# A graph layer's routing stage: statistics and running counts in wide operations, placement by two exponentials, and the second norm of all eight graphs on ACT

**Profile.** One profiled execution on the slowest core, in us unless ns is written; L12 is line 12 of the kernel. 1 busy time (PEld: TensorE's weight loads), 2 busy tenths in 40 slices (PEclk: granted clock), 3 DMA queues, 4 the chain that ended last, 5 costly groups with the idle time before them and its releaser, 6 DMA issues.

```text
span 874.8 us, 19477 instructions
## 1 busy us (share of the span) xinstructions
PE 723.1 (83%) x4114; PEld 601.6 (69%) x4114; DVE 704.4 (81%) x2835; ACT 576.5 (66%) x1220; POOL 435.2 (50%) x447
## 2 busy tenths in 40 slices
PE   2887877787785460799999999999999999999990
PEld 1666766676675460588888888877888888888870
DVE  5689999999999890488888888877788878878870
ACT  2677767766775220577777777777777777777760
POOL 0004543453454613055655656666666657666663
PEclk9999999999997555799999999999999999999995
DMA  8612232421121286455674776788666556455320
GB/s 209 201 38 74 98 123 74 135 75 61 51 82 66 80 265 215 126 161 178 224 232 163 229 253 187 252 273 285 216 221 207 173 165 218 130 183 154 113 70 17
DMA packets 98785, 137.29 MB, mean 157 GB/s; under 512 B 11349, under 2 KB 79503, under 8 KB 98720
## 3 DMA queue, kind: packets, MB, share of 16 engines
q1 hardware_dynamic: 78944, 93.60, 34.6%
q0 software_dynamic: 18304, 42.39, 13.7%
q10 hardware_dynamic: 1472, 0.60, 0.3%
HBM read 53.19 MB, written 55.57 MB: 124 GB/s over the span
## 4 chain that ended last, share of the span: by engine, by line
PE 44%; issue 4%; SPq 4%; DMA 3%; POOL 3%; DVE 3%; ACT 1%; ACTq 0%; POOLq 0%; DVEq 0%
PE ps_l L1123 19%; PE ps_l L1135 18%; PE ps_x L1112 3%; PE ps_y L1144 3%; POOL out L1210 1%; SPq L1240 1%; DMA xs<-first_rows 1%; DVE hs L1192 1%; DMA second_rows<-xs 1%; SPq L1239 1%; POOL first_rows L111 1%; SPq L106 1%; DVE xs L1202 1%; DVE hs L1184 1%; DMA xs<-second_rows 1%
## 5 line engine op out<-in xcount | busy, mean ns | idle before, releaser
L1123 PE MATMUL ps_l<-xT,w1c 128*128 128x512 f32 x912 | 244.3, 403 | 2.1 <-DVE xT L1177 1.5
L111 POOL DMA_INDIRECT first_rows<-stage x128 | 126.3, 987 | 218.9 <-DVE stage L772 155.7
L1135 PE MATMUL ps_l<-hs,w2c 128*128 128x512 f32 x912 | 229.3, 400 | 0.0
L1192 DVE TENSOR_TENSOR hs<-hf,hs 128x512 fp32r<-128x512 f32 x304 | 211.0, 700 | 10.3 <-ACT hs L1164 2.2
L1216 POOL DMA_INDIRECT second_rows<-xs x152 | 152.7, 1005 | 121.2 <-DVE xs L1202 84.3
L1157 ACT ACTIVATE hf<-ps_l,bias 128x512 f32<-128x512 f32 x304 | 195.1, 689 | 21.8 <-DVE hs L1192 10.5
L1210 POOL DMA_INDIRECT out<-xs x152 | 154.2, 1015 | 87.8 <-DVE xs L1202 48.9
L1123 PEld LDWEIGHTS ps_l<-xT,w1c 128*128 128x128 f32 x912 | 166.9, 190 | 36.1 <-issue 2.9
L1135 PEld LDWEIGHTS ps_l<-hs,w2c 128*128 128x128 f32 x912 | 166.0, 189 | 32.6
L1184 DVE CAST hs<-hf 128x512 fp32r<-128x512 f32 x152 | 78.6, 517 | 76.7 <-ACT hf L1157 74.2
L1170 ACT ACTIVATE yT<-ps_l,bias 128x512 f32<-128x512 f32 x76 | 52.4, 690 | 99.9 <-PE ps_l L1135 99.9
(11 more groups left out here) (157 smaller groups left out, 999.2 us busy)
## 6 DMA issues: line engine op xcount, KB each, us to landing
xs<-first_rows SPq DMA_DIRECT2D x38, 520.0 KB, 4.0
xs<-second_rows SPq DMA_DIRECT2D x38, 516.0 KB, 3.9
w1c<-w1s SPq DMA_DIRECT2D x31, 512.0 KB
w2c<-w2s SPq DMA_DIRECT2D x31, 512.0 KB, 3.0
tok<-in_x SPq DMA_DIRECT2D x15, 512.0 KB, 5.0
first_rows<-zeros SPq DMA_DIRECT2D x8, 520.0 KB, 4.3
second_rows<-zeros SPq DMA_DIRECT2D x8, 516.0 KB, 5.7
second_rows<-xs POOLq DMA_INDIRECT x152
```

The lines of the kernel that those rows point to most:

```text
L111: nc.gpsimd.indirect_dma_start(out=firsts_dram, out_offset=bass.IndirectOffsetOnAxis(ap=stage[r][:, b, SLOT1:SLOT1 + 1].bitcast(I32), axis=0),
L1123: last = nc.tensor.matmul(ps_l1[c][:], w1c[r][:, a, c * P:(c + 1) * P], xT[r][:, b, :], start=(n == 0), stop=(n == 2))
L1135: last = nc.tensor.matmul(ps_l2[:], w2c[r][:, a, c * D:(c + 1) * D], hs[r][:, b, c, :], start=(c == 0 and n == 0), stop=(c == HC - 1 and n ...
L1192: nc.vector.tensor_tensor(hs[q % 2][:, 1, c, :], hf[c][:], hs[q % 2][:, 0, c, :].bitcast(F32), ALU.subtract).then_inc(low_ok, 1)
```

**Timings so far.**

| | us |
|---|---|
| median of 3 runs | 881.99 (879.57 to 884.93) |
| the profiled execution | 876.57, span 874.8 |
| busy: PE, DVE, ACT, POOL | 723.1, 704.4, 576.5, 435.2 |
| DVE busy in 200 to 250 us | 48.08 of 50.00 |
| PE, ACT busy there | 39.19, 36.06 |

**Computes.**

```python
def _layernorm(x, axis=-1, eps=1e-05):
    m = jnp.mean(x, axis=axis, keepdims=True)
    v = jnp.var(x, axis=axis, keepdims=True)
    return (x - m) / jnp.sqrt(v + eps)
...
    def _L0_gnn_ref(h, adj_matrix, W, a):
        Wh = jnp.einsum('bnf,fo->bno', h, W)
        a1, a2 = (a[:Fout, 0], a[Fout:, 0])
        s1 = Wh @ a1
        s2 = Wh @ a2
        e = s1[:, :, None] + s2[:, None, :]
        e = jnp.where(e >= 0, e, ALPHA * e)
        e = jnp.where(adj_matrix[None] == 0, -jnp.inf, e)
        attention = jax.nn.softmax(e, axis=-1)
        h_prime = jnp.einsum('bij,bjo->bio', attention, Wh)
        return h_prime

    def _L0_ffn_ref(x, Wr, br, ln_g, ln_b, W1, b1, W2, b2):
        ...
        logits = xt @ Wr + br
        probs = jax.nn.softmax(logits, axis=-1)
        top_p, top_idx = jax.lax.top_k(probs, TOP_K)
        weights = top_p / top_p.sum(axis=-1, keepdims=True)
        xn = (xt - mu) * jax.lax.rsqrt(var + LN_EPS)
        xe = xn[None, :, :] * ln_g[:, None, :] + ln_b[:, None, :]
        h = jax.nn.gelu(jnp.einsum('end,edh->enh', xe, W1) + b1[:, None, :], approximate=False)
        y = jnp.einsum('enh,ehd->end', h, W2) + b2[:, None, :]
        sel = jnp.take_along_axis(y_tok, top_idx[:, :, None], axis=1)
        out = (weights[:, :, None] * sel).sum(axis=1)
        return out.reshape(B, S, D)
    x = x + _L0_gnn_ref(_layernorm(x, axis=-1), adj, L0_gnn_W, L0_gnn_a)
    x = x + _L0_ffn_ref(_layernorm(x, axis=-1), ...)
```

**Patch.** Eight aggregations of moments for either norm are replaced by five operations on all eight graphs (and on both norms), which combine the two partial means and variances. The roots end in `root[r]` after three steps with no copy, and the shift is computed from the sum of the two means. ACT writes the second norm of all eight graphs. The running counts live in `base`, an accumulator in float32 that already holds the region's start; one more block of zeros in `hot` makes the rank product yield the group's totals. The two weights are each 1 / (1 + exp(+-gap)) with the sign set by the order of the two experts, so that ACT does two exponentials. GpSimd writes the row numbers into the stage by an iota. Buffers `root`, `shift`, `mean` and `bn` are doubled.

```diff
--- before.py
+++ after.py
...
@@ -442,11 +434,10 @@
                 pe.wait_ge(both_ok, j + 1)
                 nc.tensor.matmul(rank_m, tri[:], hot[:], start=True, stop=False)
-                for s in range(1, OCT):
-                    nc.tensor.matmul(rank_m[:, s * 2 * E:], ones[:], hot[:, 0:OCT - s], start=False, stop=False)
-                nc.tensor.matmul(rank_m.rearrange("p (b l) -> p b l", l=2 * E), ones[:],
-                                 taken[:].rearrange("p l e -> p (l e)").unsqueeze(1).to_broadcast([P, OCT, 2 * E]),
-                                 start=False, stop=True).then_inc(rank_ps, 1)
+                for s in range(1, OCT + 1):
+                    last = nc.tensor.matmul(rank_m[:, s * 2 * E:], ones[:], hot[:, 0:OCT + 1 - s], start=False,
+                                            stop=(s == OCT))
+                last.then_inc(rank_ps, 1)
             def act_xhT(act, j):
                 for h in range(2):
...
@@ -485,27 +476,36 @@
             def act_gap(act, j):
                 act.wait_ge(gap_ok, j + 1)
-                nc.scalar.activation(egap[:], gap[:], ACT.Exp).then_inc(egap_ok, 1)
-
-            def act_norm1(act, j):
-                act.wait_ge(root1_ok, 2 * j + 2)
+                for l, sign_of in enumerate((1.0, -1.0)):
+                    last = nc.scalar.activation(egap[:, :, l], gap[:], ACT.Exp, scale=sign_of)
+                last.then_inc(egap_ok, 1)
+
+            def act_norm1(act, j, r):
+                act.wait_ge(root1_ok, j + 1)
                 for h in range(2):
                     if j >= 1:
                         act.wait_ge(xnT_ps, 2 * j + h - 1)
                     for b in graphs(h):
-                        last = nc.scalar.activation(xn[:, b, :], tok_of(j, b),
-                                                    ACT.Identity, bias=shift1[:, b:b + 1], scale=root1[:, b:b + 1])
+                        last = nc.scalar.activation(xn[:, b, :], tok_of(j, b), ACT.Identity,
+                                                    bias=shift[r][:, 0, b:b + 1], scale=root[r][:, 0, b:b + 1])
                     last.then_inc(xn_ok, 1)
-            def act_norm2(act, j):
-                act.wait_ge(root2_ok, 2 * j + 2)
-                for b in graphs(1):
-                    last = nc.scalar.activation(xh_of(j, b), x1_of(j, b), ACT.Identity,
-                                                bias=shift2[:, b - HALF:b - HALF + 1],
-                                                scale=root2[:, b - HALF:b - HALF + 1])
-                last.then_inc(xh2_ok, 1)
+            def act_norm2(act, j, r):
+                act.wait_ge(root2_ok, j + 1)
+                for h in range(2):
+                    for b in graphs(h):
+                        last = nc.scalar.activation(xh_of(j, b), x1_of(j, b), ACT.Identity,
+                                                    bias=shift[r][:, 1, b:b + 1], scale=root[r][:, 2, b:b + 1])
+                    last.then_inc((xh_ok, xh2_ok)[h], 1)
+
+            def pool_ids(pool, j):
+                if j >= NS:
+                    pool.wait_ge(scattered[j % NS], 16 * OCT * (j // NS))
+                nc.gpsimd.iota(stage[j % NS][:, :, ID:ID + 1].bitcast(I32), pattern=[[N, OCT], [1, 1]], base=j * OCT * N,
+                               channel_multiplier=1).then_inc(id_ok, 1)
             def pool_scatter(pool, j):
+                pool.wait_ge(id_ok, j + 1)
                 pool.wait_ge(slots_ok, j + 1)
                 scatter_rows(j % NS)
...
@@ -577,106 +577,100 @@
                                                               tok_of(j, b), ALU.mult, ALU.add)
                     last.then_inc(h_read, 1)
-            def dve_moments2(dve, j):
+            def dve_moments2(dve, j, r):
                 chain = Chain(dve, moment2_step)
                 for h in range(2):
                     dve.wait_ge(h_read, 2 * j + h + 1)
                     for b in graphs(h):
-                        chain.mark(nc.vector.bn_stats(bn2[:, b, :], x1_of(j, b)))
-                for b in range(OCT):
-                    dve.wait_ge(moment2_step, b + 1)
-                    last = nc.vector.bn_aggr(mv2[:, b, :], bn2[:, b, :])
+                        last = nc.vector.bn_stats(bn[r][:, 1, b, :], x1_of(j, b))
                 chain.mark(last)
             def dve_moments1(dve, j, r):
-                chain = Chain(dve, moment1_step)
                 dve.wait_ge(tok_in[j % TOKR], 16 * (j // TOKR + 1))
                 for b in range(OCT):
-                    chain.mark(nc.vector.bn_stats(bn[:, b, :], tok_of(j, b)))
+                    ins = nc.vector.bn_stats(bn[r][:, 0, b, :], tok_of(j, b))
+                    if b == OCT - 1:
+                        ins.then_inc(moment1_step, 1)
                     yield True
-                for b in range(OCT):
-                    dve.wait_ge(moment1_step, b + 1)
-                    last = nc.vector.bn_aggr(mv[r][:, b, :], bn[:, b, :])
-                    if b < OCT - 1:
-                        yield True
-                chain.mark(last)
+
+            def dve_roots(dve, one, two, r):
+
+
+                chain = Chain(dve, root_step)
+                n = slice(0 if one is not None else 1, 2 if two is not None else 1)
+                m = slice(n.start, 3 if two is not None else 1)
+                if one is not None:
+                    dve.wait_ge(moment1_step, one + 1)
+                if two is not None:
+                    dve.wait_ge(moment2_step, 1)
+                even, odd = bn[r][:, n, :, 1], bn[r][:, n, :, 4]
+                chain.mark(nc.vector.tensor_tensor(apart[:, n, :], even, odd, ALU.subtract))
+                yield True
+                nc.vector.tensor_tensor(mean[r][:, n, :], even, odd, ALU.add)
+                yield True
+                chain.mark(nc.vector.tensor_tensor(within2[:, n, :], bn[r][:, n, :, 2], bn[r][:, n, :, 5], ALU.add))
                 yield True
                 chain.follow()
-
-            def dve_roots(dve, one, r_one, two):
-
-
-                chain = Chain(dve, root_step)
-                if one is not None:
-                    chain.mark(nc.vector.tensor_scalar(var[:, 0, :], mv[r_one][:, :, 1], EPS, None, ALU.add))
+                chain.mark(nc.vector.scalar_tensor_tensor(apart[:, n, :], apart[:, n, :], 0.25, apart[:, n, :],
+                                                          ALU.mult, ALU.mult))
+                yield True
+                chain.follow()
+                chain.mark(nc.vector.scalar_tensor_tensor(vari[:, n, :], within2[:, n, :], 1.0 / D, apart[:, n, :],
+                                                          ALU.mult, ALU.add))
+                yield True
+                chain.follow()
+                if two is not None:
+
+
+                    nc.vector.tensor_scalar(var[:, 2, :], vari[:, 1, :], 1.0 + EPS, EPS * EPS, ALU.mult, ALU.add)
                     yield True
-                if two is not None:
-                    dve.wait_ge(moment2_step, OCT + 1)
-
-
-                    chain.mark(nc.vector.tensor_scalar(var[:, 1, :], mv2[:, :, 1], EPS, None, ALU.add))
+                chain.mark(nc.vector.tensor_scalar(var[:, n, :], vari[:, n, :], EPS, None, ALU.add))
+                yield True
+                chain.follow()
+
+                if one is not None and one >= 2:
+                    dve.wait_ge(xn_ok, 2 * one - 2)
+                if two is not None and two >= 2:
+                    dve.wait_ge(xh2_ok, two - 1)
+                chain.mark(nc.vector.tensor_scalar(seed[:, m, :].bitcast(I32), var[:, m, :].bitcast(I32),
+                                                   -0.5, ROOT_SEED, ALU.mult, ALU.add))
+                yield True
+                src, dst = seed, root[r]
+                for _ in range(3):
+                    chain.follow()
+                    chain.mark(nc.vector.tensor_tensor(tiny[:, m, :], src[:, m, :], src[:, m, :], ALU.mult))
                     yield True
                     chain.follow()
-                    chain.mark(nc.vector.scalar_tensor_tensor(var[:, 2, :], var[:, 1, :], EPS, mv2[:, :, 1],
-                                                              ALU.mult, ALU.add))
-                    yield True
-                n = slice(0 if one is not None else 1, 3 if two is not None else 1)
-                chain.follow()
-
-                chain.mark(nc.vector.tensor_scalar(seed[:, n, :].bitcast(I32), var[:, n, :].bitcast(I32),
-                                                   -0.5, ROOT_SEED, ALU.mult, ALU.add))
-                yield True
-
-                src, dst = seed, root
-                for _ in range(3):
-                    chain.follow()
-                    chain.mark(nc.vector.tensor_tensor(tiny[:, n, :], src[:, n, :], src[:, n, :], ALU.mult))
-                    yield True
-                    chain.follow()
-                    chain.mark(nc.vector.scalar_tensor_tensor(tiny[:, n, :], tiny[:, n, :], -0.5, var[:, n, :],
```

(153 more changed lines are left out.)

**After the run.** The kernel now needs 5.1% more time.

The changed kernel takes 925.0 us (924.15 to 926.93, 4 runs) against 880.78 us (879.06 to 884.93, 4 runs): the ratio is 1.051, with a 95% interval of 1.0485 to 1.0538. It is slower by 44 us. The profiled execution after has a span of 922.2 us, against 874.8 us.

A forecast was written before the change was run, and what follows sets the result against it. The prediction took a loop through ACT, TensorE and VectorE to bound each routing pass, 1.3 us longer (1.6 + 0.4 - 0.7). It summed 882 + 17 - 7 = 892 us and predicted 891 us, range 864 to 906 us.

The forecast's parts named there:

- VectorE's saving would be lost to a loop over three engines: Routing pass: VectorE sheds 3 us of 16.7, but a loop through ACT, TensorE and VectorE makes the pass longer.
- Four more graphs on ACT, 1.6 us on the loop: Routing pass: ACT writes four more graphs of the second norm ahead of the xnT copy, adding 1.6 us.
- The later gap and roots, 0.4 us: Routing pass: roots and gap come two to four turns later, plus a second exponential, adding about 0.4 us.
- A slack of 0.7 us: Routing pass: the loop was taken to have little slack, 0.7 us, subtracted from the added time.
- The sum per pass, 1.3 us: Routing pass: 1.6 + 0.4 - 0.7 = 1.3 us longer.
- 17 us in 13 full passes and 7 us given back elsewhere: Routing loses 17 us over 13 full passes; first and last passes and the plan give back 7 us.

**Why the prediction was right in its direction and wrong in its size.**

**The main cause.** Moving the second norm of all eight graphs to ACT lengthens a loop that runs through ACT, TensorE and VectorE once in each pass, and the longer wait that this gives TensorE lowers its granted clock (mean 0.83 in a full pass in place of 1.00). With that one part put alone into the kernel before, it took 916.94 us against 880.8 us. With that one part undone in the changed kernel, it took 882.81 us in place of 925.0 us. With 12 matrix products that nobody uses put into TensorE's wait in the changed kernel, it took 898.09 us: 27 of the 44 us are the clock's, and 17 us remain at the full clock, where the loop is longer. The measured 925 us lie above the forecast range, which ended at 906 us.

**That VectorE's saving would be lost to a loop over three engines** was right. Before, VectorE itself set the pass (16.45 of 16.83 us busy in one at the full clock), with the loop 0.9 us behind. Its busy time fell by 2.2 us in a pass (I had put 3 us), and no full pass became shorter for it: it now waits 5.9 us in each for the logits.

**Four more graphs on ACT, 1.6 us on the loop,** was right: from the start of xn (the first norm) to the copy of its transpose, xnT, went from 4.63 to 6.15 us, 1.52 us more.

**The later gap and roots, 0.4 us,** was too small: from VectorE's first choice operation to the start of xn went from 5.11 to 5.89 us, 0.78 us. In the trace after, the shift that xn needs is there at 212.54 us, but ACT has the exponentials of the gap (between the two best experts' logits) first in its order, and the gap is ready only at 212.83 us; xn starts at 213.08 us, 0.54 us after its shift. Before, it started 0.03 us after (183.84 and 183.87 us). So 0.51 us of the 0.78 are the wait for the gap and the two exponentials, and 0.27 us the longer chain of the roots. These shares are read from one pass of each trace; neither was run by itself.

**A slack of 0.7 us** was 0.9 us: before, at the full clock, VectorE came to the logits 7.09 us after the start of the copy of xnT, and where it waits for them, with the second norm split again or with TensorE kept busy, it starts after 6.19 us. The number was near by luck. The prediction took the slack to be small from the 1.1 us that VectorE waited for logits in nine passes, but all of them lie in two passes at the lower clock (0.42 and 0.67 us); in the other seven it never waited.

**The sum per pass, 1.3 us,** is thus 1.52 + 0.78 - 0.90 = 1.40 us at an unchanged clock, and the changed kernel with TensorE kept busy shows it: 18.24 us against 16.83 us, 1.41 us. The small errors of its terms nearly cancelled.

**The step that failed** is a term that the sum did not have. The prediction took TensorE's stretch from the copy of xnT to the logits as fixed. It grew from 6.15 to 8.40 us at the lower clock, 2.25 us in nearly every pass, more than all that was forecast. A pass at the full clock before (16.83 us) became one of 20.48 us, 3.65 us longer.

A sign of it stood in the trace that the prediction used. The pass that it read, with the first choice operation at 213.18 us, was one of two among those before 250 us whose logits came 7.8 us after the copy and not 6.15 us; its first front product took 1.91 us and the same product for the other half of the graphs 1.10 us. TensorE then waited 1.44 us before the transposes of the second norm and fell to the lower clock now and then. With a wait of 2.98 us the clock falls in every full pass. The Trainium skill, "TensorE: Matmul & The Clock Gate", section "What's actually happening", says that a clock gate in front of the array is set by how busy the array has lately been, and that it is binary. The traces agree: the record of the clock in this stage holds 0.50 and 1.00 alone, and added products in the wait took a pass's mean from 0.83 to 1.00.

**17 us in 13 full passes and 7 us given back elsewhere:** the first half failed by the clock alone, the second altogether. From the first to the twelfth choice operation the kernel lost 38.2 us (224.84 against 186.63 us for eleven passes). With TensorE kept busy these eleven took 200.59 us: 24.2 of the 38.2 us are the clock's, and the other 14.0 us, 1.27 us in a pass, are near the 1.3 us forecast. (The passes before take 16.97 us in the mean, not the 16.7 us that the prediction read.)

Before the first choice the kernel lost 4.1 us, from the twelfth to the last 4.8 us, and behind that 0.3 us: the give-back came out as a loss of 9 us. Most of it is the same cause, for with the second norm split again the first two were 1.4 us each. Of the last four passes two became shorter (15.02 to 13.26 us and 14.22 to 13.60 us), but the two beside them became longer by more. The plan, the step between routing and experts, did not become shorter: from the last choice to the first product of the experts it is 53.6 us before and 54.2 us after. What it waits for instead was not tested.

In all: 38.2 + 4.1 + 4.8 + 0.3 = 47.4 us, the difference of the two spans (922.2 - 874.8).

**What to carry to other kernels.**

An engine at 98% busy can still have almost no work to give away: measure how long before its use the operand from the other engines was ready (here 0.9 us of a pass of 16.83 us), for that is all that taking work off it can bring while the loop stays as it is. Take that measure in several passes, and at the full clock. Work moved to an engine with idle time is free only if it stands behind what the loop needs in that engine's order; here it stood in front of a copy on which TensorE waited. (Whether the second norm behind that copy would have been free was not run.) And when a forecast makes TensorE wait longer, price its stretch at both granted clocks: look in the trace for a pass that ran at the lower one, and compare the durations of the same products.

**What the runs showed of the hardware.**

Before the change TensorE waited 1.44 us in front of the transposes of the second norm in each full pass (and once more, up to 2.8 us, for the choice of experts); the clock was at 1.00 in most passes, with a dip in two of the first twelve. In the changed kernel the two waits are 2.98 and 1.76 us, and the clock fell to 0.50 once in each full pass, for 6.83 us in nearly all. With products that nobody uses in the first wait, the clock was 1.00 in every full pass up to 280 us: useless work made the kernel 27 us faster. The longest wait alone does not sort the kernels: with the second norm split again the waits were 1.44 and 1.8 us, and the clock dipped in four of the twelve passes; with the second norm moved alone they were 2.98 and 1.8 us, and the means of two passes read were 0.83 and 0.91. What does sort them, no run here shows.

The lower clock is felt by the products that ran at it: the transposes (1.94 against 1.11 us for eight) and the first product of the front (1.91 against 1.02 us) take 1.7 to 1.9 times as long. The logits behind them, with 8 columns each, take 1.85 us in both kernels' passes above only because the clock is back by then (at 204.18 us in the pass after, 1.1 us before they start). Once in the kernel before, with the last group of graphs, they ran at 0.50 and took 3.58 us, against 1.95 us for the group ahead of it at 1.00:

```profile
205.30:207.15 1.85, 1.85 (x19) 1.85 (x18) 0.00 (x0) 0.58 (x1) 0.03 (x1) 1.00 0.24 81
```

```profile
286.49 1.95 PE L401 MATMUL ps_m<-wrs,xhT 128*128 128x8 f32 x16 [0.24 <-ACT xhT L456]
...
299.35 3.58 PE L401 MATMUL ps_m<-wrs,xhT 128*128 128x8 f32 x16 [0.83 <-ACT xhT L456]
```

```profile
299.40:302.80 3.40, 3.40 (x16) 3.40 (x16) 1.79 (x3) 0.38 (x1) 2.70 (x3) 0.50 0.23 78
```
